# Second layer of a two-layer attention and expert kernel: expert projections and attention steps in a new order

## The chip, the core and the metric

The kernel runs on one core of a Trainium2 chip. The metric is the device time of one execution in microseconds (us), lower is better. The core has five engines, each with its own queue that runs in order: TensorE (PE, matmuls; PEld is its weight load), VectorE (DVE), ScalarE (ACT), GpSimd (POOL) and SyncE (SP, which here issues most DMAs). They wait for each other through semaphores. Matmuls write into eight PSUM banks of 128 x 512 float32, which GpSimd cannot read.

## What is computed

8192 tokens of width 128 (128 sequences of 64) pass two layers. Each layer adds a gated cross attention (16 heads of 8 dimensions, keys and values from a context of the same shape) and then a gated expert block. Layer one's block sends each token to one of eight experts with 512 hidden units. Layer two's block is a soft mixture over sixteen experts; cut to its core:

```python
w = softmax(where(mask > 0, relu(xn @ sn - sigmoid(gates)), -inf))   # n x 16
q, k, v = (einsum('ne,neh->nh', w, einsum('nc,ech->neh', x, p)) for p in (q_proj, k_proj, v_proj))
attn = softmax(q @ k.T / sqrt(128))          # inside each sequence of 64
o = attn @ v
out = einsum('enh,ehc->nc', einsum('ne,nh->enh', w, o), o_proj)
```

## The kernel before, in words

The work is cut into 32 units of 256 tokens, each of two tiles of 128 (t = 0 and 1). Three stages follow one another: layer one's attention with the routing of tokens to experts, then 72 slots of 128 routed rows (`slots`), then layer two, which is the stage that the change rewrites.

In layer two the float32 products are made of three matmuls of two rounded halves each: upper by upper, upper by lower, lower by upper (`expert_parts`, L1551 to L1553). The weights' halves are `proj_hi` and `proj_lo`; the hidden rows' halves are `hn_hi` and `hn_lo`, those of the token attention's result `oh_hi` and `oh_lo`. For a unit there are 16 token parts (one expert's q, k and v, 384 columns) and 4 output parts (four experts' output projection, 512 columns), each for both tiles. On tile 0 VectorE takes a part out of PSUM and accumulates it with the expert's weight (L1244, L1248; output parts L1228). On tile 1 ScalarE takes it, scaled, into one of two `scaled` buffers (L831; an output part in four pieces), and GpSimd adds it to the sum (L642). `dense_filled`, `dense_used` and `dense_added` count these steps.

Each engine has its own function `body1(u, par)`, and its order of steps is written out by hand. All run through `units`: straight-line code for the first four values of u, a hardware loop over pairs, straight-line code for the last six. An iteration u holds the attention of unit u (transposed probabilities, weighing of values), the scores of unit u+1, the loads, norm, queries, keys and values of u+2, the gates and token parts of u-1, and the token attention and output parts of u-2. All attention steps come first and then all parts of two units in one run, on three PSUM banks for each tile. Other steps that the prediction names: the first statistics and norm of a unit (`first_stats` on VectorE, `norm` with four tiny instructions on GpSimd, L542 to L545, `apply_norm` on ScalarE), the second ones (`second_stats`, `second_norm`, `apply_second_norm` L722, which gives `hn`), the mask row (`pad_row`, L533 to L536), the gather of a unit's rows (L517), the gate's softmax (L1170 to L1174), and the strided sums over experts (L1256, L1260) with the result (L1265).

A part's wait for its bank, and the two ends of a slot, cannot be told in a sentence:

```python
if n - 3 >= (0 if exists(w) else 4):
    pe.wait_ge(dense_used[t], part - 2)
...
act.activation(xsT[par][:, :], m0[:, 0:P], ACT.Copy).then_inc(b["xT_ready"], 1)
...
e = expert_of(sl + 1)
act.wait_ge(b["hT_in_psum"], sl + 2)
```

In a slot TensorE runs the hidden products of slot sl+1 (L1528), the transpose of slot sl+2's rows (L1534) and the output of slot sl (L1540); ScalarE copies the transposed rows (L776) and applies the Gelu (L783); GpSimd copies an expert's weights (L602); VectorE adds bias and residual (L1110, L1112). The expert weights of layer two are loaded and split after the slots, in the first iterations of layer two (ScalarE L859, VectorE L1273).

Of the kernel before, what the change touches and what calls it, by code (L numbers as in the profile page):

```python
# [14 lines left out]
U8 = mybir.dt.uint8  # L15
# [11 lines left out]
RING0 = 6  # L27
SLOTS = N // P + E0
# [43 lines left out]
def flamingo(nc, a, out):  # L72
    ctx = ExitStack()
    with ctx:
# [33 lines left out]
        pad_u8 = sb("pad_u8", [P, 2 * UNITS, 2, LEN], U8)  # L108
# [76 lines left out]
        gidx = [sb(f"gidx{b}", [P, 2], I32) for b in range(2)]  # L185
# [4 lines left out]
        full = sb("full", [1, SLOTS, E0 - 1])  # L190
        fullt = sb("fullt", [1, SLOTS, E0 - 1])
        slotf = sb("slotf", [1, 5, SLOTS])
# [6 lines left out]
        x3 = [sb(f"x3{b}", [P, 2, D]) for b in range(2)]  # L199
        hn = sb("hn", [P, 2, D])  # L200
# [5 lines left out]
        hnT = sb("hnT", [P, UNIT])  # L206
# [4 lines left out]
        wg = [sb(f"wg{b}", [P, 2, E1]) for b in range(2)]  # L211

        hn_hi = sb("hn_hi", [P, UNIT], F32R)
        hn_lo = sb("hn_lo", [P, UNIT], F32R)
        oh_hi = sb("oh_hi", [P, UNIT], F32R)
        oh_lo = sb("oh_lo", [P, UNIT], F32R)
# [4 lines left out]
        pbT = sb("pbT", [P, UNIT])  # L221
        ohT = sb("ohT", [P, UNIT])
        res = [sb(f"res{b}", [P, 2, D]) for b in range(2)]


        with ExitStack() as first:
            def sb_first(name, shape):
                return first.enter_context(nc.sbuf_tensor(name, shape, F32))

            w1, w2 = (sb_first(n, [P, E0 * F0]) for n in ("w1", "w2"))  # L230
            xs = [sb_first(f"xs{b}", [P, ROWW]) for b in range(RING0)]
# [5 lines left out]
        proj_lo = sb("proj_lo", [P, E1, 4, D], F32R)  # L237
        stage = [sb(f"stage{b}", [P, 4, 4, D]) for b in range(2)]
        qkv = [sb(f"qkv{t}", [P, 3, D]) for t in range(2)]
        scaled = [sb(f"scaled{b}", [P, 4 * D]) for b in range(2)]  # L240
        outs = sb("outs", [P, E1, D])
        osum = sb("osum", [P, 4, D])
        oall = sb("oall", [P, 2, D])
        qkT = sb("qkT", [P, 2, UNIT])

# [8 lines left out]
        part_bank = ((s_bank[0], s_bank[1], po), (s_bank[2], s_bank[3], tb))  # L254
# [7 lines left out]
                 "logits_in_psum", "logits_ready", "exp8_ready", "idx_ready")  # L262
        only = ({"exp8_ready"}, {"pad_row_ready", "pool_pad", "idx_ready"})
# [12 lines left out]
        stage_loaded = [sem(f"stage_loaded_{b}") for b in range(2)]  # L276
# [5 lines left out]
                  "o1_ready", "osum_ready", "res_ready")  # L282
        f = {n: sem(f"f_{n}") for n in fnames}
        load = {n: sem(f"load_{n}") for n in ("first", "scalar", "late", "moe", "pad")}
# [34 lines left out]
        def tokens_part(v):  # L319


            return 20 * v, 18 * v

        def outputs_part(v):

            return 20 * v + 16, 18 * v + 15

        def slots(eng, body):

            for sl in range(-2, RING0):  # L330
                body(sl, sl % RING0, sl % 2, sl // RING0)
            with eng.Fori(1, SLOTS // RING0 - 1) as i:
                for n in range(RING0):
                    body(i * RING0 + n, n, n % 2, i)
            for sl in range(SLOTS - RING0, SLOTS):
                body(sl, sl % RING0, sl % 2, sl // RING0)

# [14 lines left out]
        def _(sp):  # L352
# [3 lines left out]
            def load_unit(layer, v, par):  # L356
                if layer == 0:
                    sp.dma_start(xin[par][:, :, :], tokens(a["x"], v)).then_inc(x_loaded[0][par], 16)
                sp.dma_start(cin[par][:, :, :], tokens(a["ctx_1024"], v)).then_inc(ctx_loaded[layer][par], 16)
# [16 lines left out]
            def body(layer, u, par):  # L376
                q = s[layer]
                if exists(u + 3) and not (isinstance(u, int) and u < -1):
                    if layer == 0:
                        wait(sp, q["residual_ready"], u + 2)  # L380
                    wait(sp, q["xc_in_psum"], u + 2)
                    load_unit(layer, u + 3, 1 - par)
                if exists(u + 2):
                    place_keys(layer, u + 2)
# [17 lines left out]
            def load_stage(c):  # L402

                if c >= 2:
                    sp.wait_ge(split_done, c - 1)
# [1272 lines left out]
```

## Time and profile before

| | us |
|---|---|
| median of 3 runs (1994.54 to 2000.15) | 1999.41 |
| the profiled execution | 1994.41 |
| its span, first to last instruction | 1992.7 |
| busy: PE / DVE / ACT / POOL | 1767.4 / 1270.7 / 1185.0 / 1145.2 |
| mean granted TensorE clock | 0.949 of full speed |

Busy time is summed over all stages. A matmul's end is modelled and matmuls overlap, so a busy TensorE is not one at its peak. A wait row names who waited for whom; the stage of a row is read from its start in us from the start of the span.

### The profile page before, as it was taken

The numbers are of one execution on the slowest core, as the hardware profiler recorded it, in microseconds if no ns is written. First come the engines' busy times: TensorE is split into PE (matmuls) and PEld (weight loads), VectorE is DVE, ScalarE is ACT, GpSimd is POOL, SyncE is SP. The second block draws the span as 40 slices with busy tenths as digits, with TensorE's granted clock in tenths as the row PEclk, the third lists the DMA queues.
The fourth block names the chain that finished last, engine by engine and source line by source line (L and its number), as shares of the span: only waits on it lengthen the run. The fifth ranks groups of instructions, "written<-read, shape, count | busy, mean of one in ns | idle before, by whom it ended". The sixth has DMA issues, their size and how long they took to land.

```text
span 1992.7 us, 54602 instructions
## 1 busy us (share of the span) xinstructions
PE 1767.4 (89%) x16279; PEld 1551.9 (78%) x16280; DVE 1270.7 (64%) x3603; ACT 1185.0 (59%) x2930; POOL 1145.2 (57%) x1712
## 2 busy tenths in 40 slices
PE   6999999949995898999989998999989998999886
PEld 4888888838884787888878887888878887888775
DVE  3677767652222666777667776677667777677655
ACT  3777777726664556665566555565566655565543
POOL 2344444432223476677766776677766777677654
PEclk9999999969997899999999999999999999999978
DMA  2211222243332200000000000000000000000000
GB/s 83 92 63 63 71 66 69 76 107 85 88 88 84 70 15 14 16 13 21 16 13 16 16 21 13 14 14 18 18 13 16 13 24 13 13 17 15 6 4 6
DMA packets 92531, 74.00 MB, mean 37 GB/s; under 512 B 13072, under 2 KB 79920, under 8 KB 92336
## 3 DMA queue, kind: packets, MB, share of 16 engines
q1 hardware_dynamic: 84736, 58.96, 10.0%
q0 software_dynamic: 5120, 12.62, 2.0%
q10 hardware_dynamic: 2608, 1.59, 0.4%
q8 instruction: 34, 0.56, 0.1%
q14 instruction: 33, 0.27, 0.1%
HBM read 36.91 MB, written 19.44 MB: 28 GB/s over the span
## 4 chain that ended last, share of the span: by engine, by line
PE 47%; issue 17%; POOL 16%; ACT 7%; DVE 6%; DMA 3%; SPq 2%; ACTq 1%; POOLq 1%; DVEq 0%
POOL qkv L642 10%; PE s_bank L1551 5%; PE s_bank L1553 4%; PE s_bank L1552 4%; PE po L1415 4%; PE s_bank L1377 4%; PE po L1540 3%; PE tb L1398 3%; PE s_bank L1528 3%; DMA kx<-k 2%; PE s_bank L1386 2%; PE m L1347 2%; DVE qkv L1248 2%; SPq L366 2%; PE m L1441 1%
## 5 line engine op out<-in xcount | busy, mean ns | idle before, releaser
L642 POOL TENSOR_TENSOR qkv<-qkv,scaled 128x384 f32<-128x384 f32 x480 | 488.4, 1017 | 78.3 <-ACT scaled L831 36.8
L831 ACT ACTIVATE scaled<-s_bank,wg 128x384 f32<-128x384 f32 (+1 forms) x576 | 259.7, 488 | 184.7 <-POOL qkv L642 105.4
L1551 PE MATMUL s_bank<-proj_hi,hn_hi 128*128 128x384 f32 x704 | 240.9, 342 | 31.0 <-DVE qkv L1248 30.8
L1553 PE MATMUL s_bank<-proj_hi,hn_lo 128*128 128x384 f32 x704 | 236.4, 336 | 0.0
L1552 PE MATMUL s_bank<-proj_lo,hn_hi 128*128 128x384 f32 x704 | 235.5, 335 | 0.0
L1248 DVE SCALAR_TENSOR_TENSOR qkv<-s_bank,wg,qkv 128x384 f32<-128x384 f32 x320 | 196.4, 614 | 32.7 <-PE s_bank L1553 16.4
L1398 PE MATMUL tb<-ident,prob 128*128 128x128 f32 x1024 | 166.0, 286 | 51.0 <-ACT pT L730 50.1
L730 ACT ACTIVATE pT<-tb 128x512 f32<-128x512 f32 x256 | 152.3, 595 | 73.2 <-PE tb L1398 71.6
L947 DVE TENSOR_REDUCE mx<-s_bank 128x8 fp32r<-128x512 f32 x256 | 166.4, 683 | 41.3 <-PE s_bank L1377 41.3
L1415 PEld LDWEIGHTS po<-vb,pT 128*64 128x64 f32 x4096 | 148.1, 138 | 40.6 <-issue 33.0
L831 ACT ACTIVATE scaled<-tb,wg 128x384 f32<-128x384 f32 (+1 forms) x288 | 129.6, 487 | 73.1 <-POOL qkv L642 39.3
L1398 PEld LDWEIGHTS tb<-ident,prob 128*128 128x128 f32 x1024 | 119.5, 147 | 67.8 <-issue 59.1
L1415 PE MATMUL po<-vb,pT 128*64 128x18 f32 x4096 | 171.9, 215 | 0.4 <-ACT pT L730 0.4
L1551 PEld LDWEIGHTS s_bank<-proj_hi,hn_hi 128*128 128x128 f32 x704 | 132.0, 188 | 42.5 <-DVE qkv L1248 40.6
L642 POOL TENSOR_TENSOR osum<-osum,scaled 128x512 f32<-128x512 f32 x96 | 123.8, 1289 | 65.1 <-ACT scaled L831 60.9
L703 ACT ACTIVATE prob<-s_bank 128x512 f32<-128x512 f32 x256 | 149.7, 605 | 12.8 <-PE s_bank L1386 11.3
L712 ACT ACTIVATE xn<-xin,shift,rstd 128x128 f32<-128x128 f32 x128 | 56.2, 486 | 136.5 <-POOL shift L545 136.5
L1377 PEld LDWEIGHTS s_bank<-kx,q 32*128 32x128 f32 x3072 | 101.5, 195 | 45.4 <-issue 27.8
L1377 PE MATMUL s_bank<-kx,q 32*128 32x256 f32 x3072 | 114.6, 295 | 22.1 <-DMA kx<-k 21.8
L1552 PEld LDWEIGHTS s_bank<-proj_lo,hn_hi 128*128 128x128 f32 x704 | 132.2, 188 | 1.4
L1553 PEld LDWEIGHTS s_bank<-proj_hi,hn_lo 128*128 128x128 f32 x704 | 131.9, 187 | 0.0
L1256 DVE TENSOR_REDUCE oall<-outs 128x64 f32<-128x1024 f32 x64 | 128.6, 2011 | 0.0
(279 smaller groups left out, 4272.6 us busy)
## 6 DMA issues: line engine op xcount, KB each, us to landing
kx<-k SPq DMA_DIRECT2D x256, 64.0 KB, 1.9
xs<-sorted_in SPq DMA_DIRECT2D x72, 128.5 KB, 2.1
cin<-in_ctx SPq DMA_DIRECT2D x64, 128.0 KB, 2.2
sorted_out<-yo SPq DMA_DIRECT2D x72, 64.0 KB, 1.6
xin<-in_x SPq DMA_DIRECT2D x32, 128.0 KB, 2.2
w<-in_L_ffn_W SPq DMA_DIRECT2D x16, 256.0 KB, 5.0
out_x<-res SPq DMA_DIRECT2D x32, 128.0 KB, 1.8
sorted_in<-zrow ACTq DMA_DIRECT2D x1, 1156.5 KB, 9.2
```

Of the source, the lines that this page charges most:

```text
L642: g.tensor_tensor(into, into, scaled[k % 2][:, 0:cols], ALU.add).then_inc(dense_added, 1)
L703: act.activation(prob[j][:, :, :, :].rearrange("p t r k -> p (t r k)"), s_bank[j][:, :], ACT.Exp, scale=SCALE).then_inc(q["exp_ready"], 1)
L730: act.activation(pT[j % 2][:, :, :, :], tb[:, :].rearrange("p (r t n) -> p r t n", r=2, t=2), ACT.Copy).then_inc(q["probT_ready"], 1)
L831: return act.activation(into, src, ACT.Copy, scale=weight)
L947: v.tensor_reduce(mx[:, j, :], s_bank[j][:, :].rearrange("p (a k) -> p a k", k=LEN), AX_X, ALU.max)\
L1248: v.scalar_tensor_tensor(out=acc, in0=part_bank[0][(4 + k) % 3][:, 0:3 * D], scalar=wg[1 - par][:, 0, k:k + 1], in1=acc, op0=ALU.mult, op1 ...
L1377: ins = pe.matmul(s_bank[j][:, UNIT * t:UNIT * t + UNIT], beside[:, at:at + 2, :], kx[quad, :, ks, own], start=False, stop=True, skip_grou ...
L1398: ins = pe.transpose(tb[:, col:col + P], prob[j][:, t, 2 * r:2 * r + 2, :], ident[:, :])
L1415: ins = pe.matmul(po[64 * half:64 * half + 64, col:col + 2 * VW], pT[j % 2][:, t, r, 64 * half:64 * half + 64], vb[par][:, seq, 2 * j + r, ...
L1551: pe.matmul(bank[:, 0:cols], hi[:, tile], of(proj_hi), start=True, stop=False)
L1552: pe.matmul(bank[:, 0:cols], hi[:, tile], of(proj_lo), start=False, stop=False)
L1553: return pe.matmul(bank[:, 0:cols], lo[:, tile], of(proj_hi), start=False, stop=True)
```

## The change

Layer two is straight-line code now: `upper_units` calls each engine's `body1(u)` for u from -5 to 33, with constants in all waits. A body u holds the token parts of unit u, the output parts of unit u-1 and its token attention, and the whole cross attention from scores to heads and output of unit u+2, with the loads further ahead. Token parts are written between the attention steps. The banks are shared by phase: the first two token parts use the banks of the transposed probabilities and of the weighed values (one for each tile), the others the four score banks, two for each tile. There are four `scaled` buffers, four of `x3` and `wg`, two of `hn_hi`, `hn_lo` and `qkv`. The gate products use the bank m0 and the token weights m1. The strided sums become pairwise sums (`fold`, `total`).

The weights of layer two's experts are loaded by SP in slots 0 to 3. In 32 of the slots VectorE rounds 256 columns into `proj_hi`, and GpSimd subtracts them into `proj_lo`. To make room, the mask's flags are loaded into a buffer that the slots reuse, and GpSimd packs them ahead of the slots (`upper_consts`). `xsT` is copied by VectorE in place of ScalarE. `late_consts` moves from the end of layer one to its unit 1. The gather reads its indices in place.

```diff
+        entry_bank = (tb, po)
+        part_bank = (s_bank[0:2], s_bank[2:4])
...
+        def upper_units(eng, body):
+            for u in range(-5, UNITS + 2):
+                body(u)
...
         @block.sync
         def _(sp):
...
             def slot(sl, n, par, rnd):
+                if isinstance(sl, int) and 0 <= sl < 4:
+                    load_proj(sl)
...
         @block.gpsimd
         def _(g):
...
+            def upper_consts():
+                for par in range(2):
+                    g.wait_ge(scattered[par], 16 * UNITS)
+                g.wait_ge(load["pad"], 16)
+                for h in range(2):
+                    rows = slice(LEN * h, LEN * h + LEN)
+                    g.tensor_copy(pad_u8[rows, :, :], pad_all[rows, :, h, :]).then_inc(setup["consts"], 1)
+                    g.wait_ge(setup["consts"], 4 + h)
...
+            def lower_proj(k):
+                g.wait_ge(upper_ready, k + 1)
+                cols = bass.ds(k * SPLIT, SPLIT)
+                g.tensor_tensor(flat(proj_lo)[:, cols], flat(proj_raw)[:, cols], flat(proj_hi)[:, cols], ALU.subtract)\
+                    .then_inc(split_done, 1)
+            slots(g, slot, lower_proj)
...
+            def body1(u):
+                lower_hidden(u + 1)
+                add(u, "q", 1)
+                if exists(u + 3):
+                    residual(1, u + 3, (u + 3) % 2)
+                add(u, "q", 2)
+                add(u, "q", 3)
+                gather(u + 5)
+                for k in range(4, 7):
+                    add(u, "q", k)
+                if exists(u + 4):
+                    norm(1, u + 4)
+                add(u, "q", 7)
+                lower_heads(u - 1)
+                for k in range(8, 11):
+                    add(u, "q", k)
+                pad_row(u + 3)
+                for k in range(11, E1):
+                    add(u, "q", k)
+                hidden_norm(u + 2)
+                for k in range(1, 4):
+                    add(u, "o", k)
...
         @block.scalar
         def _(act):
...
+            def body1(u):
+                copy_hidden(u + 1)
+                take(u, "q", 0)
+                exp_bank(u + 2, 0)
+                token_exp(u - 1)
+                exp_bank(u + 2, 1)
+                upper_qk(1, u + 3)
...
+                take(u, "q", 8)
+                copy_pT(q, u + 2, 3)
+                take(u, "q", 9)
+                apply_norm(1, u + 4, u % 2)
...
+                copy_xcT(q, u + 4)
+                take(u, "o", 0)
+                apply_second_norm(1, u + 2, lambda t: x3[(u + 2) % 4][:, t, :], lambda t: hn[:, t, :])
+                for k in range(1, 4):
+                    take(u, "o", k)
...
         @block.vector
         def _(v):
...
             def slot(sl, n, par, rnd):
+                if slot_exists(sl + 2):
+                    v.wait_ge(b["xT_in_psum"], sl + 3)
+                    v.tensor_copy(xsT[par][:, :], m0[:, 0:P]).then_inc(b["xT_ready"], 1)
...
+            def body1(u):
+                token_keys(u - 1)
+                total(u - 2)
...
+                take(u, "q", 7)
+                if exists(u + 1):
+                    gate_softmax(u + 1, gates, wg[(u + 1) % 4])
+                take(u, "q", 8)
+                first_stats(1, u + 4, u % 2)
+                for k in (9, 10):
+                    take(u, "q", k)
+                normalise(q, u + 2)
+                for k in (11, 12, 13):
+                    take(u, "q", k)
+                if exists(u + 2):
+                    add_residual(1, u + 2, u % 2, x3[(u + 2) % 4][:, :, :])
+                    second_stats(1, u + 2, x3[(u + 2) % 4])
...
         @block.tensor
         def _(pe):
...
+            def upper_scores(u):
+                v = u + 2
+                if exists(v):
+                    pe.wait_ge(s[1]["pad_row_ready"], v + 1)
+                    wait(pe, s[1]["exp_ready"], 4 * v)
+                    for t in range(2):
+                        wait(pe, dense_used[t], parts_until(u))
...
+            def body1(u):
+                token_transposes(u - 1)
+                upper_normed(u + 1)
+                upper_scores(u)
+                token_scores(u - 1)
+                tokens_parts(u, 0)
+                gate_products(u + 1)
+                subtract_bank(u + 2, 0)
+                upper_queries_keys(u + 3)
+                subtract_bank(u + 2, 1)
+                upper_values(u + 3)
+                subtract_bank(u + 2, 2)
+                tokens_parts(u, 1)
+                subtract_bank(u + 2, 3)
+                tokens_parts(u, 2, 3)
+                upper_probs(u + 2, 0)
+                tokens_parts(u, 4)
+                token_weights(u - 1)
+                upper_weigh(u + 2, 0)
+                upper_probs(u + 2, 1)
+                tokens_parts(u, 5, 6)
+                token_values(u - 1)
+                upper_weigh(u + 2, 1)
+                upper_probs(u + 2, 2)
+                tokens_parts(u, 7, 8)
...
+                tokens_parts(u, 14, 15)
+                upper_in(u + 4)
+                outputs_parts(u, 0, 1, 2, 3)
+            upper_units(pe, body1)
```

A part k of TensorE waits until part k-2 of its tile has been taken from the same bank, so output part 3 waits for output part 1. Here `add` is the old addition (L642), `take` the old L831, L1244, L1248 and L1228.

## Rows read from the trace of the kernel before

**Rows 1.** Windows: us, busy of each engine, granted clock, DMA; experts, layer two

```profile
445.00:612.00 167.00, 153.58 (x1224) 140.78 (x1224) 46.73 (x146) 103.48 (x361) 43.00 (x70) 0.98 0.31 85
740.00:1853.00 1113.00, 1023.54 (x8250) 910.88 (x8248) 789.72 (x1901) 662.03 (x1599) 779.49 (x1060) 0.97 0.05 16
```

**Rows 2.** Waits from 740 to 1853 us: total us, times, longest

```profile
ACT scaled L831 <- POOL qkv L642: 113.3, 215, 0.8
...
PE tb L1398 <- ACT pT L730: 46.0, 27, 1.8
```

**Rows 3.** Windows inside one unit: the 3 us behind TensorE's wait

```profile
1408.00:1411.00 3.00, 3.00 (x11) 2.53 (x12) 1.26 (x5) 2.23 (x6) 0.00 (x0) 0.51 0.00 0
```

**Rows 4.** Chain of waits in one unit: start us, us, piece

```profile
1399.80 0.86 PE s_bank L1365 x4
1400.67 1.63 PE s_bank L1377 x44
...
1404.35 0.54 PE tb L1398 x4
...
1408.96 1.28 PE s_bank L1386 x3
...
1411.95 0.60 PE po L1415 x16
...
1414.23 1.09 PE m L1347 x8
...
1421.79 0.17 PE s_bank L1552
```

**Rows 5.** Timeline of GpSimd in straight-line code, two stretches: start us, us

```profile
687.82 17.21 POOL L642 TENSOR_TENSOR qkv<-qkv,scaled 128x384 f32<-128x384 f32 x15 [2.58 <-ACT scaled L831]
...
1890.84 0.19 POOL L542 TENSOR_TENSOR vareb<-mvb,eps 128x2 f32<-128x2 f32 x1 [1.18 <-DVE mvb L923]
...
1892.44 0.20 POOL L619 TENSOR_TENSOR dvar<-mvb,width 128x2 f32<-128x2 f32 x1
```

**Rows 6.** Groups by line: busy us, mean ns; 740:1853 us, the last of 448:612

```profile
L517 POOL DMA_INDIRECT xin<-sorted_out,gidx x52 | 56.2, 1081 | 32.1 <-POOL gidx L512 23.6 <-issue 8.6
...
L632 POOL TENSOR_TENSOR oh_lo<-ohT,oh_hi 128x256 fp32r<-128x256 f32 x27 | 19.9, 736 | 65.4 <-ACT ohT L819 65.4
...
L536 POOL TENSOR_TENSOR mask_pad<-pad_unit,causal 128x128 bf16<-128x128 f32 x27 | 12.3, 455 | 2.1
...
L602 POOL COPY w_slot<-w 128x512 f32 x70 | 43.0, 614 | 121.0 <-PE s_bank L1528 121.0
```

**Rows 7.** Timeline of the same unit, ScalarE and VectorE

```profile
1400.51 0.29 DVE L919 BATCH_NORM_STATS2 st6b<-x 128x6 f32<-128x128 f32 x1 [0.19 <-DVE x L981]
...
1405.62 0.88 ACT L722 ACTIVATE hn<-x,shiftb,rstdb 128x128 f32<-128x128 f32 x2 [1.50 <-POOL shiftb L545]
...
1416.96 1.14 ACT L831 ACTIVATE osum<-s_bank,wg 128x128 f32<-128x128 f32 x4 [0.46 <-PE s_bank L1553]
...
1418.27 0.18 DVE L1170 TENSOR_TENSOR wg<-ex,gm 128x32 f32<-128x32 f32 x1
...
1426.93 0.62 DVE L1248 SCALAR_TENSOR_TENSOR qkv<-po,wg,qkv 128x384 f32<-128x384 f32 x1
```

**Rows 8.** Line 1265: ns min/median/max

```profile
L1265 DVE SCALAR_TENSOR_TENSOR res<-oall,tg,x x32: 474/1019/1048, 738.5 to 1989.1; 128x256 f32<-128x256 f32 x32
```

**Rows 9.** Chain of waits ahead of and in the routed experts

```profile
434.81 9.15 DMA sorted_in<-zrow
...
528.38 1.00 PE po L1540 x8
529.38 0.89 PE s_bank L1528 x8
```

**Rows 10.** Timeline: first token part of unit 0, and of unit 31

```profile
683.75 0.41 PE L1551 MATMUL s_bank<-proj_hi,hn_hi 128*128 128x384 f32 x1
...
1946.57 0.33 PE L1551 MATMUL s_bank<-proj_hi,hn_hi 128*128 128x384 f32 x1
```

More of the change, by code:

```diff
@@ L210, in flamingo @@
         gtop = sb("gtop", [P, 2])
[L211 to L216, printed above, removed]
+        wg = [sb(f"wg{b}", [P, 2, E1]) for b in range(4)]
         smx = sb("smx", [P, 2])
@@ L634, in body1 @@
-                if exists(u + 3):
-                    gather(u + 3, 1 - par)
-                def add(into, cols, part, before, k):
-                    g.wait_ge(dense_used[1], part + k + 1)
-                    if k > 1:
-                        g.wait_ge(dense_added, before + k - 1)
-                    g.tensor_tensor(into, into, scaled[k % 2][:, 0:cols], ALU.add).then_inc(dense_added, 1)
-                if exists(u - 2):
-                    for k in range(1, 4):
-                        add(osum[:, :, :].rearrange("p g n -> p (g n)"), 4 * D, *outputs_part(u - 2), k)
@@ L647, in body1, with lower_hidden @@
-                if exists(w):
-                    for k in range(1, E1):
-                        add(qkv[1][:, :, :].rearrange("p c n -> p (c n)"), 3 * D, *tokens_part(w), k)
-            g.wait_ge(load["pad"], 16)
-            gather(0, 0)
-            units(g, body1)
+            def lower_hidden(v):
+                if exists(v):
+                    g.wait_ge(s[1]["x1T_ready"], v + 1)
+                    g.tensor_tensor(hn_lo[v % 2][:, :], hnT[:, :], hn_hi[v % 2][:, :], ALU.subtract)\
+                        .then_inc(f["hn_lo_ready"], 1)
@@ L834, in body1, with token_weights @@
-                if exists(w):
-                    part, before = outputs_part(w)
-                    if not exists(u - 1):
-                        act.wait_ge(f["res_ready"], w)
-                    for k in range(4):
-                        act.wait_ge(dense_filled[1], part + k + 1)
+            def token_weights(v):
+                if exists(v):
+                    act.wait_ge(f["pT_in_psum"], v + 1)
+                    act.activation(pbT[:, :], m1[:, 0:256], ACT.Copy).then_inc(f["pT_ready"], 1)
@@ L1166, in gate_softmax @@
                 v.wait_ge(f["wexp_ready"], u + 1)
-                if not exists(u + 2):
-                    wait(v, dense_used[1], 20 * (u - 1))
                 step.wait()
@@ L1392, in transpose_probs @@
                     wait(pe, q["probT_ready"], 4 * u + j)
-                    if j == 0 and q is s[1]:
-                        wait(pe, dense_used[1], 20 * u - 26)
                     for t in range(2):
```

813 lines of the change are left out of this document (462 added, 351 removed).

## The prediction, made blind

> **What bounds the kernel now.** I read the stages first: the routed experts take 167 us, and the stretch from 740 to 1853 us holds 27 units of layer two of about 41 us [rows 1]. TensorE is busy 92% of that stretch, yet the waits show no long wait for it; its longest is 1.8 us in each unit, for a copy of transposed probabilities [rows 2]. Over the 3 us behind that wait its granted clock is 0.51, the lower of its two levels, 1.2 GHz [rows 3]. The same list has ScalarE waiting for GpSimd's additions 215 times [rows 2]: GpSimd adds the sixteen parts of the second token tile one by one, 1.15 us each in straight-line code (17.21 us for 15) [rows 5]. So two things are near the bound, TensorE's instructions and GpSimd's queue. The change thins out the first. I ask what it does to the second.
>
> **The new period.** All bodies but the ends are alike, so I walk one, counting from B, the moment TensorE begins body u with the token transposes, to the next B. Waits that come in time are left out; each engine runs its list in order.
>
> 1. TensorE. The mask products of the next unit wait for ScalarE to have taken the last output part of the body before (dense_used over all parts): two of its four-piece takes (1.14 us [rows 7]) lie behind the one that let B happen, and TensorE used about 0.95 of that, so B+1.35. Then up to the first half of token part 7: mask 0.86, scores 1.63, subtractions four times 0.22 (three took 1.28 at half clock), values 1.09, three times transposed probabilities at 0.54, twice weighing at 0.60 [rows 4], and five small groups (queries and keys, token scores, gate products, token weights, token values) that I put at 2.6 together, 0.5 each, as a group of four to eight such instructions in the same rows. That is 9.9 us. Seven and a half pairs of parts of six matmuls at 0.175 add 7.8 [rows 4]. B+19.0 (1.35 + 9.9 + 7.8).
> 2. The clock. In step 5 TensorE stands idle for 3 to 4 us before B, longer than the wait that costs it its clock today [rows 2, 3]. Three microseconds at 0.51 do 1.5 us of work, so 1.5 is lost. Part of it falls before the mask's wait and part ends in step 5; I take 1.0 here. The bounds are 0 (the clock holds) and 1.5. B+20.0.
> 3. VectorE takes part 7 (0.65 with its latency of 0.2 before it), then the gate's softmax, four small instructions at a pitch of 0.21 (0.85), then part 8 (0.65), then the first statistics of unit u+4, two of 0.29 and two small ones, 0.95 [rows 7]. B+23.3.
> 4. GpSimd. Its list is: hn_lo, additions 1 to 6 with a residual and a gather among them, then norm(u+4), which waits for exactly these statistics, then addition 7, oh_lo, additions 8 to 10, the mask row, additions 11 to 15, then hidden_norm(u+2). Addition 1 can start when ScalarE has taken part 1, near B+10.8. Six additions 6.9, the residual 0.75 (as oh_lo) and the two gathers of 1.08 with a gap of half a microsecond before each, 3.2 [rows 6] put GpSimd in front of norm at B+21.6; it then stands 1.7 us. Everything behind the statistics is serial: four tiny instructions 1.6 (from 1890.84 to 1892.44 [rows 5]), nine additions at 1.147, 10.3, oh_lo 0.8, the mask row 1.4 (a copy of about 0.3 and two of 0.46), the four tiny instructions of the second norm 1.6 [rows 5, 6]. That is 15.7. B+39.0.
> 5. ScalarE's apply_second_norm(u+2) waits for that, 0.9, and stands in its queue ahead of output part 1 (1.15) [rows 7]. TensorE's last output part on the second tile needs the bank of output part 1 and so waits too: three matmuls of 512 columns, 0.43 each at half clock (that is what a subtraction of 512 columns shows there [rows 3, 4]), 1.3; at full clock about 0.95. B+42.3.
>
> So T is about 42.3 us, though TensorE's own work is only some 36: 22 for the parts, 14 for the rest. The new order frees TensorE, and the time goes to the chain statistics, GpSimd, ScalarE, last output part. Both ends of T: without the clock's loss and with the additions at the pitch of the old loop (1.085) it is 40.4; with the full loss and a microsecond of small TensorE waits ahead of part 7 it is 43.8. I take 42.3, as the row that is nearest to an idle TensorE in this very stage lost its clock [rows 3].
>
> **The other terms.**
> - Routed experts. A slot is 1.00 + 0.89 us of TensorE [rows 9] and one transpose, 0.1, but 167 us over 72 slots is 2.3 [rows 1]. The copy of the transposed rows moves from ScalarE, where it stood before the Gelu, to VectorE. If that frees all waits it gains about 0.2 in each slot, 14 us. Against it: in 32 slots VectorE rounds 256 columns (price not in the trace; between the 0.29 of a 128-column statistic and the 0.62 of a 384-column accumulation [rows 7]) after its two own instructions, GpSimd subtracts (0.73, as oh_lo [rows 6]) and only then copies the weights of the slot after next. From the end of TensorE's slot: VectorE 1.3, subtraction 0.8, copy 0.7, then TensorE 2.1, 4.9 us for two slots, where 4.1 were possible: 13 us given back. Net gain 2; ends -12 and +14. The two flag copies on GpSimd ahead of it (4096 elements a row each, 4.9 us by its weight copy of 512 in 0.61 [rows 6]) run beside the 9.15 us of filling the zero rows [rows 9]; I cost them nothing, and 3 us if the constants behind them come on top.
> - Entry. Loading and splitting the expert weights leaves this stage (it lay beside waits), and the two gathers go out together, so unit 0 is some 3 us earlier. But attention of units 0, 1 and 2 is now in bodies that end before the next scores begin: from the scores of one unit to those of the next about 23 us (scores 2.8, maxima and exponents 5.2, four rounds of transposing, copying, weighing at 2, heads and output 3, norm 4). I get the first token part at 684, where it is 683.75 now [rows 10]: zero, minus the 2 us above. Bounds: 10 either way.
> - Ends. Body 0 has no outputs and no sums (36.5), bodies 1 to 27 take T, bodies 28 and 29 no longer load or norm (38 and 35.5), body 30 has parts alone (26). Now the first token part of unit 31 comes at 1946.57, and 46.1 us are left behind it [rows 1, 10]; I get 46.3 for that: the token transposes wait for the same fifteen additions, the outputs of unit 30 now come ahead of them (2), and the closing sums are shorter (2).
>
> Sum: 684 - 2 + 36.5 + 27 x 42.3 + 38 + 35.5 + 26 + 46.3 = 2006 us of span. The profiled execution of before has 1992.7 of span and 1994.4 in all, so 2008, 0.7% above it and 0.4% above the median of the runs, 1999.4. The point of balance with the profiled execution is T = 41.8.
>
> **A rule of the skill on the sums.** The row first: the result instruction, with two SBUF inputs on VectorE, took 474 ns at best and 1019 in the median [rows 8]; I read that as GpSimd's additions running beside it. The Trainium skill, "SBUF — State Buffer", Who interferes with whom, says that a VectorE instruction with two SBUF inputs contends with a GpSimd instruction that reads SBUF, one blocking the other. By that rule the new folded sums, which have two SBUF inputs in place of one strided input, would be late beside the additions. What that would make is rival 2.
>
> **Rivals.**
> 1. Not slower: the clock holds and the statistics come before GpSimd has done its sixth addition. It decides at B+21.6: with step 2 at zero and part 8 taken early, GpSimd never stands, and T = 21.6 + 15.7 + 0.9 + 1.15 + 0.95 = 40.3, or 1954 us. For it: parts spread between attention give VectorE room, and at full clock I am only a microsecond off that point. Against it: GpSimd's own queue still leaves TensorE idle at the last output part, and that idling is what costs the clock today [rows 3]. Chance 0.3; a TensorE-bound T of 37 (1865 us), which needs GpSimd's additions to be much cheaper than in any row, another 0.04.
> 2. Slower still: the sums. The total of the body before needs the last output addition (B+3.3) and then has two instructions on VectorE ahead of the first maximum; at twice their length [rows 8] that is 1.1 more on VectorE, which then holds TensorE's first subtraction. T = 43.4, 2038 us. Chance 0.12.
> 3. Nothing to be seen: half of the clock's loss and the shorter additions, T between 41.6 and 42, 1988 to 2000. Chance 0.14.
> My forecast has the remaining 0.4.
>
> About 0.3% is what a measurement of this kernel can tell from no change. Slower 0.50 (forecast and rival 2, less what of the forecast lies within 0.3% of the median), same 0.15, faster 0.35. The range takes in rival 1 and rival 2, 1953 to 2042; the likeliest case alone has 1990 to 2030.
>
> **What would show it.** Right: bodies about 42 us apart; GpSimd waits one to two us in each for VectorE's statistics, and ScalarE for shiftb; TensorE idle before the last output part of the second tile, granted clock near 0.5 behind it; the expert stage within 10 us of 167. Wrong: GpSimd idle in the middle of a body while TensorE never waits at the last output part; or bodies under 40 us; or the first token part before 670.

## The result, and the profile after

The changed kernel takes 2044.77 us (median of 8 runs, 2043.18 to 2050.78); the kernel before, beside it, 1998.66 (1991.91 to 2002.51). The ratio is 1.0242, 95% interval 1.0225 to 1.0259: slower, as forecast, but above the forecast of 2008 and 2.8 us above the range's upper end. The profiled execution took 2047.98, with a span of 2046.3 against 1992.7 before.

First the steady stage: the waits of the changed kernel between 760 and 1950 us (who waited for whom: us in total, times, longest).

```profile
PEld s_bank L1715 <- ACT scaled L908: 107.1, 28, 4.2
ACT hn L786 <- POOL shiftb L589: 102.6, 28, 4.1
POOL vare L586 <- DVE mv L1011: 57.4, 27, 3.1
...
PE s_bank L1857 <- DVE mx L1278: 1.4, 3, 0.6
```

Read from the bottom of the chain: in each body GpSimd stands 2.1 us for VectorE's first statistics, ScalarE 3.7 us for the shift of the second norm, and TensorE 3.8 us for the bank that ScalarE's output part 1 frees. TensorE's old wait for transposed probabilities [rows 2] is gone, and GpSimd's additions hold ScalarE twice, 1.2 us in all, where they did so 215 times.

The timeline has one such body, from token transposes to token transposes, and ahead of it the entry (start us, us, instruction, idle before and its releaser).

```profile
434.00 0.97 POOL L623 DMA_INDIRECT sorted_in<-xr,posi  x1 [0.30 <-issue]
...
439.88 7.25 POOL L543 COPY pad_u<-pad_all 64x4096 uint8<-64x4096 uint8 x2 [4.91 <-issue]
...
447.99 5.83 SPq L461 DMA_DIRECT2D xs<-sorted_in  x6
...
449.22 2.94 POOL L636 TENSOR_TENSOR simn<-simq,half_pos 128x16 f32<-128x16 f32 x1
...
450.27 0.45 PE L1663 MATMUL m<-ident,xs 128*128 128x128 f32 x1 [11.21 <-DMA xs<-sorted_in]
...
458.02 0.29 DVE L1196 COPY xsT<-m 128x128 f32<-128x128 f32 x1
458.45 2.05 PE L1657 MATMUL s_bank<-xsT,w_slot 128*128 128x128 f32 x8 [7.74 <-DVE xsT L1196]
...
486.07 1.06 PE L1657 MATMUL s_bank<-xsT,w_slot 128*128 128x128 f32 x8
...
507.19 1.06 PE L1657 MATMUL s_bank<-xsT,w_slot 128*128 128x128 f32 x8
...
614.96 1.06 PE L1657 MATMUL s_bank<-xsT,w_slot 128*128 128x128 f32 x8
...
624.44 1.06 PE L1657 MATMUL s_bank<-xsT,w_slot 128*128 128x128 f32 x8
...
707.47 0.45 PE L1715 MATMUL tb<-proj_hi,hn_hi 128*128 128x384 f32 x1
...
745.93 0.44 PE L1715 MATMUL tb<-proj_hi,hn_hi 128*128 128x384 f32 x1
...
1287.97 1.05 PE L1739 MATMUL m<-ident,qkv 128*128 128x128 f32 x4
...
1307.81 0.34 PE L1717 MATMUL s_bank<-proj_hi,hn_lo 128*128 128x384 f32 x1
...
1310.77 0.25 DVE L1011 BATCH_NORM_AGGREGATE mv<-st 128x2 f32<-128x6 f32 x2
1311.10 0.19 POOL L586 TENSOR_TENSOR vare<-mv,eps 128x2 f32<-128x2 f32 x1 [2.09 <-DVE mv L1011]
...
1318.99 5.94 POOL L692 TENSOR_TENSOR qkv<-qkv,scaled 128x384 f32<-128x384 f32 x5
...
1326.22 0.67 POOL L589 TENSOR_TENSOR shiftb<-shiftb,minus 128x2 f32<-128x2 f32 x1
1326.92 0.88 ACT L786 ACTIVATE hn<-x,shiftb,rstdb 128x128 f32<-128x128 f32 x2 [3.77 <-POOL shiftb L589]
1328.88 0.79 PE L1715 MATMUL s_bank<-proj_hi,oh_hi 128*128 128x512 f32 x1 [3.50 <-ACT scaled L908]
1330.32 1.05 PE L1739 MATMUL m<-ident,qkv 128*128 128x128 f32 x4
...
1332.02 1.57 DVE L1344 TENSOR_TENSOR sums<-outs 128x512 f32<-128x512 f32 x1
...
1883.11 0.44 PE L1715 MATMUL tb<-proj_hi,hn_hi 128*128 128x384 f32 x1
```

Counted from B = 1287.97: the first half of part 7 is done at B+20.2 (forecast 20.0), the statistics at B+23.05 (23.3), the shift at B+38.9 (39.0), the next token transposes start at B+42.35 (42.3). From the first token part of unit 1 (745.93) to that of unit 28 (1883.11) a body takes 42.1 us. Below, the period is this time counted by the token transposes of units 0 to 27; it is 42.2 here.

The clock shows in windows of the same body, and of the entry (us, busy of PE, PEld, DVE, ACT, POOL, granted clock, DMA share, GB/s).

```profile
1327.00:1330.00 3.00, 1.12 (x3) 0.93 (x4) 0.00 (x0) 2.86 (x10) 2.15 (x4) 0.78 0.00 0
1330.00:1333.00 3.00, 2.96 (x16) 1.61 (x14) 1.58 (x2) 1.80 (x6) 2.66 (x3) 0.65 0.00 0
1333.00:1336.00 3.00, 3.00 (x62) 2.80 (x63) 2.83 (x7) 0.00 (x0) 1.19 (x2) 1.00 0.02 5
...
640.00:707.00 67.00, 42.83 (x391) 32.71 (x394) 17.10 (x65) 24.66 (x54) 21.49 (x45) 0.68 0.09 26
```

So where did the 40 us between the forecast's span of 2006 and the 2046 come from? Not from the period. The forecast's terms beside the trace:

| term | forecast | measured | difference |
|---|---|---|---|
| to the first token part of unit 0 | 682 | 707.5 | +25.5 |
| body 0 | 36.5 | 38.5 | +2 |
| 27 bodies | 1142 | 1137 | -5 |
| bodies 28 to 30 | 99.5 | 108.5 | +9 |
| behind the first token part of unit 31 (1991.57) | 46.3 | 54.7 | +8.4 |

The entry splits further against the kernel before, of which the timeline has these starts of the last scatter and of a first and a last slot:

```profile
431.17 0.97 POOL L585 DMA_INDIRECT sorted_in<-xr,posi  x1 [0.31 <-issue]
...
436.53 2.94 POOL L594 TENSOR_TENSOR simn<-simq,half_pos 128x16 f32<-128x16 f32 x1 [4.39 <-DVE simq L907]
...
444.74 3.65 SPq L437 DMA_DIRECT2D xs<-sorted_in  x4
...
447.86 2.04 PE L1528 MATMUL s_bank<-xsT,w_slot 128*128 128x128 f32 x8 [0.52 <-ACT xsT L776]
...
607.05 1.06 PE L1528 MATMUL s_bank<-xsT,w_slot 128*128 128x128 f32 x8
```

From the last scatter to the first slot 16.7 us became 24.5, from the first slot to the last 159.2 became 166.0, from there to the first token part 76.7 became 83.0; the remaining 2.8 is the end of layer one, which is not a fixed time: in the 14 profiles below that leave layer one as it is, the last scatter starts between 426.25 and 433.81.

### The profile page after: what moved, and what is told of

The parts are those of the page before. It is cut to its first block, busy times and chain, and to the rows that moved or that the text cites. A ratio compares the mean times of both kernels' runs of the same rounds, so it can differ in the third digit from the quotient of the medians.

```text
span 2046.3 us, 50888 instructions
## 1 busy us (share of the span) xinstructions
PE 1792.0 (88%) x16279; PEld 1546.7 (76%) x16280; DVE 1305.7 (64%) x3767; ACT 1161.6 (57%) x2854; POOL 1185.7 (58%) x1682
## 4 chain that ended last, share of the span: by engine, by line
PE 49%; POOL 17%; issue 4%; ACT 4%; DVE 3%; DMA 1%; POOLq 0%; DVEq 0%; ACTq 0%
POOL qkv L692 11%; PE s_bank L1715 7%; PE s_bank L1717 6%; PE s_bank L1716 6%; PE po L1544 4%; PE tb L1529 3%; PE s_bank L1510 3%; PE s_bank L1657 3%; PE po L1669 2%; PE s_bank L1848 2%; ACT scaled L908 2%; PE s_bank L1857 1%; PE m L1796 1%; POOL rstdb L587 1%; PE m L1739 1%
## 5 line engine op out<-in xcount | busy, mean ns | idle before, releaser
L904 ACT ACTIVATE scaled<-s_bank,wg 128x384 f32<-128x384 f32 x448 | 260.7, 582 | 194.7 <-PE s_bank L1717 189.4
L1319 DVE SCALAR_TENSOR_TENSOR qkv<-s_bank,wg,qkv 128x384 f32<-128x384 f32 x448 | 274.3, 612 | 133.7 <-PE s_bank L1717 130.0
L1715 PE MATMUL s_bank<-proj_hi,hn_hi 128*128 128x384 f32 x896 | 321.2, 358 | 0.7 <-DVE qkv L1319 0.7
L1716 PE MATMUL s_bank<-proj_lo,hn_hi 128*128 128x384 f32 x896 | 302.0, 337 | 0.0
L1717 PE MATMUL s_bank<-proj_hi,hn_lo 128*128 128x384 f32 x896 | 301.6, 337 | 0.0
L1715 PE MATMUL s_bank<-proj_hi,oh_hi 128*128 128x512 f32 x256 | 113.0, 441 | 96.9 <-ACT scaled L908 94.9
L692 POOL TENSOR_TENSOR sums<-sums,scaled 128x512 f32<-128x512 f32 x96 | 128.1, 1334 | 39.2 <-ACT scaled L908 32.1
L1322 DVE TENSOR_TENSOR outs<-s_bank,wg 128x512 f32<-128x512 f32 x128 | 88.4, 691 | 64.4 <-PE s_bank L1717 64.4
L844 ACT ACTIVATE hT<-s_bank,b_cols 128x128 f32<-128x128 f32 x288 | 82.4, 369 | 82.5 <-PE s_bank L1657 82.5
L908 ACT ACTIVATE scaled<-s_bank,wg 128x128 f32<-128x128 f32 x384 | 105.9, 371 | 18.5 <-PE s_bank L1717 18.4
```

Of the source, the lines that this page charges most:

```text
L692: g.tensor_tensor(into, into, scaled[m % SCALED][:, 0:cols], ALU.add).then_inc(dense_added, 1)
L904: ins = act.activation(into, bank[:, 0:3 * D], ACT.Copy, scale=wg[v % 4][:, 1, k:k + 1])
L908: ins = act.activation(part[:, cols] if k else sums[:, 1, e, :], bank[:, cols], ACT.Copy, scale=wg[v % 4][:, 1, 4 * k + e:4 * k + e + 1])
L1319: v.scalar_tensor_tensor(out=acc, in0=bank[:, 0:3 * D], scalar=wg[w % 4][:, 0, k:k + 1], in1=acc, op0=ALU.mult, op1=ALU.add).then_inc(dens ...
L1322: v.tensor_tensor(outs[:, 4 * k:4 * k + 4, :], bank[:, :].rearrange("p (e n) -> p e n", e=4), bcast(wg[w % 4][:, 0, 4 * k:4 * k + 4], D, 2 ...
L1715: pe.matmul(bank[:, 0:cols], hi[:, tile], of(proj_hi), start=True, stop=False)
```

## Experiments

Each run starts from the changed kernel and is timed beside the kernel before; ratios are to that. The median of the kernel before lies between 1991.7 and 1998.9 us beside these runs, so a few us between runs of different groups tell nothing.

**The period: two steps moved alone.** One on GpSimd, one on VectorE:

```diff
-                for k in range(11, E1):
+                add(u, "q", 11)
+                hidden_norm(u + 2)
+                for k in range(12, E1):
                     add(u, "q", k)
-                hidden_norm(u + 2)
```

> One step moved on GpSimd: the second norm of unit u+2 stands behind the 11th addition of a body, not behind the 15th. Theory (the period is GpSimd's serial queue from the first statistics on, ending at ScalarE's second norm and TensorE's last output part): the norm is ready about 4 us sooner, ScalarE no longer holds the output takes, and TensorE's next token transposes then wait for addition 15 instead, which ends about 40 us after the body began. Period 42.2 -> 40.0 to 40.6, so 45 to 60 us less than the 2045 of the changed kernel: 1985 to 2000. The wait of ScalarE for shiftb (102 us in all) falls under 20. Rival (TensorE's work at its throttled clock sets the period): the wait moves to another place and the time stays within 10 us of 2045.

```diff
                 take(u, "q", 5)
+                first_stats(1, u + 4, u % 2)
                 take(u, "q", 6)
...
                 take(u, "q", 8)
-                first_stats(1, u + 4, u % 2)
```

> One step moved on VectorE: the first statistics of unit u+4 stand behind the take of part 5, not part 8, so GpSimd's norm finds them ready. Theory (GpSimd's 2.1 us wait in each body lies on the serial chain): period 42.2 -> 40.1, 27 to 29 bodies, 55 to 60 us less than 2045: 1985 to 1990. GpSimd's wait for mv (57 us in all) goes to nearly nothing and nothing takes its place. Rival (the wait is slack: GpSimd would stand at additions 7 to 10 for ScalarE's takes anyway): under 15 us less, with new waits of GpSimd for scaled.

The statistics early gave 1962.27 us, ratio 0.9861 (0.9842 to 0.9881): from 2.4% slower to 1.4% faster by one line, and further than the 1985 to 1990 expected. The period fell from 42.2 to 39.3. Counted from B (means of 24 bodies), GpSimd's norm starts 2.0 us sooner; 0.4 more go between it and the shift, and 0.5 behind the shift, where TensorE's wait for the last output bank fell to 1.4 us and its granted clock is 1.00. Waits and windows of that run:

```profile
PEld s_bank L1715 <- ACT scaled L908: 39.9, 29, 1.4
ACT hn L786 <- POOL shiftb L589: 35.2, 29, 1.3
```

```profile
1317.69:1320.69 3.00, 2.01 (x9) 1.26 (x8) 1.93 (x3) 2.75 (x10) 2.06 (x5) 1.00 0.01 3
1320.69:1323.69 3.00, 2.33 (x27) 1.45 (x29) 2.12 (x2) 1.87 (x7) 2.71 (x3) 1.00 0.00 0
```

The wait of GpSimd for mv is gone from the list. The second norm early gave 2014.88, ratio 1.0119 (1.0100 to 1.0139), 30 us less where 45 to 60 were expected: ScalarE's wait for shiftb went, but the period is still 41.0. TensorE now waits for addition 15 (53.0 us in 29 bodies) and for VectorE's maxima (36.4 us, 25 times).

**Both together, and why they do not add.**

> The moves of the two runs before together: first statistics behind the take of part 5, second norm behind addition 11. Theory (one serial queue on GpSimd; with both waits gone the token transposes wait only for addition 15, and GpSimd's own work from part 1 on is 25 us behind a start at 11 us): period 36.5 to 38, 27 x 1.5 to 2.5 us less than the 1962 of the early statistics alone: 1895 to 1925, and the granted clock stays above 0.95 in the bodies. Rival (TensorE at 38 to 39 us is already the bound in that run): 1950 to 1962.

It gave 2017.12, ratio 1.0123 (1.0098 to 1.0148): 55 us slower than the early statistics alone. The expectation missed, and the waits of that run say why.

```profile
POOL vareb L586 <- DVE mvb L1012: 41.3, 26, 1.8
PE m L1740 <- POOL qkv L692: 42.9, 25, 1.8
...
PE s_bank L1858 <- DVE mx L1279: 37.4, 25, 1.9
...
DVE sums L1348 <- POOL sums L692: 30.7, 25, 2.6
```

```profile
1314.00:1317.00 3.00, 2.44 (x6) 1.85 (x7) 2.96 (x9) 1.10 (x3) 0.00 (x0) 0.59 0.00 0
```

GpSimd now reaches the second norm before its statistics are there and waits 1.6 us; these and the norm's 3 us stand ahead of additions 12 to 15. TensorE's token transposes wait for addition 15, the output additions follow later still, VectorE's closing sums wait for those, the maxima stand behind the sums, and TensorE's subtraction waits for the maxima and finds its clock at 0.59. The same queue is the bound; the step was put in a worse place in it.

**Filling GpSimd's idle time.** GpSimd waits some 7 us in each body for part 1. The residual, the gather and the mask row need no part, so they can stand there:

```diff
                 lower_hidden(u + 1)
-                add(u, "q", 1)
                 if exists(u + 3):
                     residual(1, u + 3, (u + 3) % 2)
-                add(u, "q", 2)
-                add(u, "q", 3)
                 gather(u + 5)
-                for k in range(4, 7):
+                pad_row(u + 3)
+                for k in range(1, 7):
                     add(u, "q", k)
...
-                pad_row(u + 3)
```

> As the run beside it, and the residual, the gather and the mask row stand ahead of GpSimd's first addition, where it waits about 7 us in each body for part 1. Theory (GpSimd's queue still ends the body in the run beside it): another 3 to 4.5 us of GpSimd's chain go, the period falls to TensorE's own 36 to 37, 15 to 40 us less than the run beside it. Rival (TensorE is already the bound there): the same time within 8 us; GpSimd then waits for scaled in the middle of the body.

With the second norm still behind addition 11 it gave 2024.00, ratio 1.0138 (1.0104 to 1.0171): nothing gained, as GpSimd comes to the norm earlier and waits there 3.0 us (77.6 in 26 bodies). So the next runs put the norm back.

> Early statistics, and on GpSimd the residual, the gather and the mask row ahead of the first addition; the second norm stays behind addition 15. Theory (the order of GpSimd's list decides, and the second norm ahead of the additions was the wrong place, since the token transposes, then the output additions and VectorE's closing sums, come late by its 3 us): additions then follow ScalarE's takes, the second norm ends about 36 us after the body began in place of 38, period 39.3 -> 37.5 to 38.5, 20 to 45 us less than the 1962 of the early statistics alone. Rival (GpSimd's waits for takes in the middle of the body cost as much as the moved steps): 1955 to 1965.

> As the run beside it, with the second norm behind addition 14. Theory: ScalarE gets its shift a microsecond sooner and addition 15 ends at about 37 us, no later than TensorE's output parts: period 36.8 to 37.8, up to 20 us less than the run beside it. Rival (what comes behind addition 15, the output additions and the closing sums, already holds the maxima of the next body, so 3 us there cost more than they give): 10 to 40 us more than the run beside it, with a wait of TensorE for VectorE's maxima.

Measured: 1936.00, ratio 0.9701 (0.9685 to 0.9718), period 38.5, with the norm behind addition 15 (26 us below the early statistics alone); 1929.62, ratio 0.9668 (0.9652 to 0.9684), period 38.1, behind addition 14 (36.8 to 37.8 expected). The granted clock is 1.00 over the bodies of the second, and the two waits of TensorE that its list shows are 0.8 us at most.

**The closing sums.** They are VectorE's first work in a body, ahead of the maxima.

```diff
                 token_keys(u - 1)
-                total(u - 2)
...
                 max_bank(u + 2, 3)
+                total(u - 2)
                 result(u - 2)
```

> VectorE's closing sums of unit u-2 stand behind the last maximum instead of ahead of the first. Theory (in the bodies without attention TensorE waits 1 to 4 us for VectorE's take of part 0, which stands behind these sums): 3 to 5 us less in each of the last two or three bodies, the period itself unchanged within 0.2 us: 6 to 12 us less in all, 2033 to 2039. Rival of the prediction (sums beside GpSimd's additions hold the maxima): the period falls too, by 1 us or more, and the time by 30 or more.

The time rose to 2072.52, ratio 1.0387 (1.0358 to 1.0416), where a fall was expected. The ends gained, but the period went to 43.5: VectorE now stands idle for the scores, then does the sums, and everything behind, the first statistics among it, is 1.3 us later (B+24.3 for B+23.0, means of 24 bodies). Two rows of its timeline:

```profile
1315.11 0.68 DVE L1344 TENSOR_TENSOR sums<-outs 128x512 f32<-128x512 f32 x1
```

```profile
1330.32 0.20 POOL L586 TENSOR_TENSOR vare<-mv,eps 128x2 f32<-128x2 f32 x1 [3.09 <-DVE mv L1011]
```

So this is the forecast's chain measured from the other side: statistics 1.3 us later, period 1.3 us longer. With early statistics the same move should cost nothing:

> As the run before it, with the closing sums behind the last maximum. Theory (that move cost 28 us alone because it put 3 us ahead of the first statistics, which GpSimd waited for; with early statistics that no longer counts): within 10 us of the run before it or up to 25 less, where the maxima were held by the sums. Rival (the takes of parts 0 to 3 that it delays cost by themselves): 20 us or more above it.

It gave 1928.16, ratio 0.9666 (0.9650 to 0.9682): the same as without it. And only at the end, where no attention is left (from the body of unit 30 on):

> The closing sums stand behind the take of part 0 from unit 30's body on only, where no attention is left. Theory (there TensorE waits 2 to 4 us in each body for the take of part 0 behind the sums, and its clock falls behind that): the period stays at 42.2, and from the start of body 30 to the end 7 to 10 us go: about 2036. Rival (the gain at the end in the run with the sums late everywhere came from elsewhere): under 3 us.

The median was 2043.72, ratio 1.0220 (1.0203 to 1.0237), where about 2036 was expected: no difference that the times can show. The trace can: the period is 42.2, and from the token transposes of body 30 to the end 89.9 us became 83.8, 6 us for the 7 to 10 expected (88.5 to 90.6 in the other runs that leave the closing sums in place). TensorE's wait for the take of part 0 there fell from 4.1 to 1.2 us; the granted clock from those token transposes to the next ones rose from 0.95 to 1.00, and in the body behind from 0.89 to 1.00.

**The entry: flags, loads, stores.** The flags packed in layer one:

```diff
+                if isinstance(u, int) and 28 <= u < 31:
...
+                    upper_flags(u - 28) if u < 30 else upper_consts()
```

> The mask flags are packed by GpSimd in layer one's units 28 to 30, not ahead of the slots. Theory for the late entry (SyncE's first row loads wait for the packed flags, and VectorE's first copy stands behind the similarity norm that GpSimd starts only after them): the first slot starts 8 to 10 us sooner (at 449 to 451 instead of 458), and the time falls by as much, to about 2036. Rival (the zero rows and the routing table hold the first slot anyway): under 3 us.

2042.42, ratio 1.0258 (1.0238 to 1.0277). The stretch from the last scatter to the first slot is 15.7 us (24.5), so the flags did hold it. But the last scatter comes at 439.30, and at 441.86 in the other run with this move (below), later than in any profile without it, the first slot at 454.95 instead of 449 to 451, and the 2036 expected were missed. In layer one GpSimd now has the 7 us of packing and also waits for earlier scatters ahead of it; which of the two delays the last scatter is not shown. What is left of the gain cannot be told from nothing.

The 4 MB of weights, one 256 KB transfer in each slot from 0 to 17 (a few halved), or six output buffers in place of two (of these the wait is shown):

```diff
-                    wait(v, stored[par], 8 * (sl - par))
+                    wait(v, stored[n], 16 * rnd)
```

> The 4 MB of expert weights are loaded with one transfer in each of slots 0 to 17, not four in each of slots 0 to 3. Theory (four 256 KB transfers ahead of each store in SyncE's queue hold back the stores, and VectorE waits for its output buffers): the gap between 469 and 485 us goes, 9 to 11 us less, about 2035. Rival (the bytes themselves hold the rows, wherever they are issued): the same time is lost, spread over slots 2 to 18, and the gain is under 4 us.

> Six output buffers and six store semaphores in the slots in place of two. Theory (while 4 MB of weights come in, stores land late and VectorE waits for its two buffers, which then holds the copy of the next rows): the gap between 469 and 485 us goes, first to last slot falls from 166 to about 156, 8 to 11 us less than the 2045 of the changed kernel. Rival (the row loads themselves are late, since the bytes fill the queues): the wait moves to TensorE's transposes of rows, 164 or more, under 3 us.

2044.55, ratio 1.0261 (1.0236 to 1.0285), and 2045.43, ratio 1.0234 (1.0217 to 1.0251): nothing in either; both theories missed, and both rivals named what came. First to last slot is 170.3 and 165.4 us. With six buffers VectorE no longer waits for stores, but TensorE waits for rows:

```profile
479.36 0.33 PE L1663 MATMUL m<-ident,xs 128*128 128x128 f32 x1 [1.71 <-DMA xs<-sorted_in]
```

So neither the place where the loads are issued nor the buffers set the time. That the bytes themselves make rows and stores late is the reading that is left; no run left the loads out.

**The split beside the slots.** GpSimd's subtraction one slot later, behind the next weight copy:

```diff
-                if beside and n < 4:
-                    beside(n)
+                if beside and lag <= n < 4 + lag:
+                    beside(n - lag)
...
```

> GpSimd subtracts a piece of the split one slot later, behind the next slot's weight copy, so it no longer waits for VectorE's rounding ahead of that copy. Theory (the chain VectorE's rounding, subtraction, weight copy gives back 0.6 us in each of 32 slots): the slots' stage is 15 to 20 us shorter (from 166 to 147 to 151 between the first and the last slot), and the time falls by as much, to about 2027. Rival (GpSimd's subtraction itself, or VectorE's third instruction, is too long for a slot): under 6 us.

2027.49, ratio 1.0163 (1.0137 to 1.0189), and 149.3 us from first to last slot (166.0): as expected. In its timeline GpSimd copies straight behind the subtraction, and slots follow each other at 1.9 us:

```profile
508.96 0.73 POOL L650 TENSOR_TENSOR proj_lo<-proj_raw,proj_hi 128x256 fp32r<-128x256 f32 x1 [0.61 <-DVE proj_hi L1211]
509.63 0.61 POOL L644 COPY w_slot<-w 128x512 f32 x1
```

**Together.**

> The first run of this row with the split's subtraction one slot later. The two act in different stages, so the times add: 16 to 18 us less than the first run of this row, 1900 to 1925.

> Early statistics, residual, gather and mask row first on GpSimd, second norm behind addition 14, closing sums late, subtraction one slot later, six output buffers. Theory: the terms act in different stages and add: 1928 less 16 for the subtraction less 8 to 11 for the stores: 1900 to 1906. Rival (with the subtraction out of the way the stores' wait is covered): 1908 to 1914.

> As the run before it, with the flags packed in layer one. Theory (that shortens the stretch from the last scatter to the first slot from 24 to 16 us, but puts 7 us of GpSimd into layer one's last units): 0 to 4 us less than the run before it. Rival: the same or more, where layer one's last units take all of it back.

Early statistics, idle time filled and the later subtraction: 1919.99, ratio 0.9618 (0.9598 to 0.9637), the 16 us less than without the last of these that were expected. With the second norm behind addition 14, the sums late and six output buffers as well: 1914.36, ratio 0.9580 (0.9564 to 0.9596), faster than both kernels; the 1900 to 1906 of the theory were missed, and the time is at the edge of the rival's range. From first to last slot it takes 146.6 us, where the two runs with the later subtraction and two buffers take 149.3 and 148.7: the six buffers may be worth 2 us there, which the times cannot tell. With the flags in layer one: 1916.93, ratio 0.9593 (0.9577 to 0.9609), the same. The bodies' clock, changed kernel and combined one, between 760 and 1740 us:

```profile
760.00:1740.00 980.00, 897.70 (x7042) 773.34 (x7041) 686.67 (x1677) 570.84 (x1370) 678.57 (x866) 0.95 0.06 17
```

```profile
760.00:1740.00 980.00, 941.25 (x7740) 827.00 (x7740) 735.33 (x1853) 624.66 (x1510) 757.45 (x945) 1.00 0.06 18
```

## Why the prediction came out as it did

**The period: right in its number and its chain, one term by luck.** Its marks in the body came within 0.3 us; only GpSimd stood in front of the norm 0.6 earlier (1309.01, B+21.0, for B+21.6), and so longer, without consequence. The chain statistics, GpSimd, ScalarE, last output part is what the waits show. It was tested from both sides: statistics earlier, 2.9 us less; statistics 1.3 us later, 1.3 us more.

The clock fell behind B as step 2 had it (0.65 granted, for near 0.5), but its price of 1.0 did not decide there. With the statistics early the granted clock is 1.00 on both sides of B, and the first half of part 7 still ends at B+20.2, as in the changed kernel (B+20.1; means of 23 bodies). Part 0 ends 0.7 us sooner, but TensorE then waits 0.4 us in each body for VectorE's maxima, and the rest is step 1's own sum, some 0.8 too low. So B+20.0 was met partly by luck. The smaller part of the clock in step 5 (0.35) fits the 0.5 us that went behind the shift.

**Rival 1** named the right condition (statistics ahead of GpSimd's sixth addition), but the statistics come 2 us too late for it; moved to meet it, it gives 39.3, a microsecond better than the 40.3 worked out.

**Rival 2** had the right price and no one to pay it. The closing sums take 1.57, 1.04 and 0.42 us beside GpSimd's output additions, 0.68, 0.69 and 0.42 where the run with late sums put them beside none: 1.2 us more in each body (1.1 forecast). But TensorE waited for a maximum 3 times in 28 bodies, 1.4 us in all. The cover was the scores, which end when the sums do: the first maximum starts at B+5.4, and at B+5.2 with the sums out of its way (means of 24 bodies).

The Trainium skill, "SBUF — State Buffer", Who interferes with whom, has the two engines contend for a shared pair of ports, and the order of issue decide which of them is blocked. The trace agrees: the sum at 1332.02 starts behind GpSimd's addition at 1331.78 and takes 1.57 us for 0.68, while the earlier pairwise sum at 1323.37 starts ahead of an addition and takes its 0.69, and that addition takes 1.31 us, where the four before it take 1.01 each.

```profile
1323.37 0.69 DVE L1336 TENSOR_TENSOR outs<-outs 128x512 f32<-128x512 f32 x1
```

```profile
1323.61 1.31 POOL L692 TENSOR_TENSOR qkv<-qkv,scaled 128x384 f32<-128x384 f32 x1
```

**The entry: the step that failed.** The first token part was put at 682, 10 either way, with a net gain of 2 in the routed experts; it came at 707.5. Against the kernel before 2.8 us of this are layer one's; the other 20.9 lie in three places.

- Ahead of the slots, 7.8 us. The flags were to run "beside the 9.15 us of filling the zero rows", at nothing or 3. For the row loads that holds: SyncE starts them 14.0 us behind the last scatter, 13.6 before. What the step left out is what stands behind the flags. They start only when the scatter has landed, and GpSimd's similarity norm (`simn`) behind them starts 15.2 us behind the scatter, 5.4 before. VectorE's steps for gates and places wait for that norm, and VectorE's first copy of transposed rows, which the change took from ScalarE, stands behind those: TensorE transposed the rows at 450.27, the copy starts at 458.02. With the flags packed earlier the stretch was 8.8 us shorter.
- In the slots, 6.8 us longer instead of 2 shorter. Between the last load and the first piece of the split, the trace has eleven slots (486.07 to 507.19) at 1.92 us. At that pitch 71 would take 136 us for the 159.2 of before, so the gain of the change in the slots was put at 14 and is some 23. The 46 slots with the split (507.19 to 614.96) took 2.34 each, 19 us more than at 1.92, where the split was sized at 13; its subtraction one slot later gave 16.7 back. The 4 MB of loads, which the prediction only moved out of the next stage, had no term in this one: the nine slots up to 486.07 took 27.6 us, 10 more than at 1.92. These are estimates from one trace; the start of the slots has part of the 10 in any case, as the first six of the kernel before took 15.1 us and later ones 13.3.
- From the last slot to the first token part, 6.3 us more than before. Attention ahead of the first part was put at about 23 us from scores to scores; it took 25.3 and 28.1 (651.14, 676.46, 704.60), in a stretch with a granted clock of 0.68. What of this is the clock was not taken apart.

**The ends, the other step.** Bodies 28 to 30 came 9 us above figures given without their working, and the tail 8 above a sum that started from the old tail. Body 30 alone took 33.1 for 26. In the run that moves the closing sums there, body 30 and the tail lost 6 us together (33.1 to 29.8, 54.7 to 51.8): the take of part 0 behind the closing sums with the clock behind it, which attention covers in the other bodies and nothing covers here. In the tail the forecast had the token transposes wait for the same fifteen additions as before. They came 26.4 us behind the first token part of unit 31 (2018.02), before 20.9, and TensorE did not wait for an addition there; behind them 28.2 us were left, before 25.2, with longer waits for VectorE (4.1 for the probabilities, before 2.5). The rest was not taken apart.

**The range.** Its upper end came from rival 2's period alone. The entry's own bound (10 us) was too narrow and the ends had none; with terms of 25 and 17 outside, the sum of a correct period left the range.

## What to carry to other kernels

In a body that all engines walk in a fixed order, a serial queue with small steps in it (here GpSimd's) can hold the fastest engine by where a step stands, not by how long it is: one line moved was worth nearly 4% here. When such a step is moved, ask what it now stands ahead of; two moves that each gain can lose together. And price what is not periodic, entry and ends, by its own waits: what a body hides, the ends show.

## What the runs showed of the hardware that was not expected

With 4 MB of loads beside the slots, first to last slot took 166.0 us, 170.3 with the loads spread over 18 slots, 165.4 with six output buffers. While the loads pass (452 to 490 us of the changed kernel) the DMA busy share is 0.57, at 162 GB/s, and the nine slots from 458.45 to 486.07 take 27.6 us where the eleven behind them take 1.92 each. The waits changed places and the time stayed; why is not shown, as no run left the loads out. And the last scatter of layer one starts between 426.25 and 434.00 in profiles that have that layer in common, so that a gain of 7 us shows in the trace and not in the times.
